# Norm statistics ahead of the gated products in two local-attention blocks, and the final residual moved into the last block's drain

**Profile.** One profiled execution on the slowest core, in us unless ns is written; L12 is line 12 of the kernel. 1 busy time (PEld: TensorE's weight loads), 2 busy tenths in 40 slices (PEclk: granted clock), 3 DMA queues, 4 the chain that ended last, 5 costly groups with the idle time before them and its releaser, 6 DMA issues. The chain is left out here.

```text
span 5028.6 us, 220082 instructions
## 1 busy us (share of the span) xinstructions
PE 4506.2 (90%) x82384; PEld 3378.9 (67%) x82384; DVE 3884.2 (77%) x8191; ACT 3169.0 (63%) x6718; POOL 2725.1 (54%) x3917
## 2 busy tenths in 40 slices
PE   3568949999999999999999999999998687999996
PEld 3556726777777777777777777777776454666665
DVE  6985567888888888888888888888886766777775
ACT  2004526777777777777777777777776445777775
POOL 0012136666666666766666766666664335555552
PEclk7988969999999999999999999999999688999998
DMA  2001134555555555555555555555553004444442
GB/s 78 1 1 33 40 85 124 145 139 143 140 145 138 139 142 137 143 134 151 135 149 132 151 137 146 135 147 136 147 136 97 11 13 110 116 111 117 116 113 76
DMA packets 704922, 564.46 MB, mean 112 GB/s; under 512 B 223492, under 2 KB 629864, under 8 KB 704008
## 3 DMA queue, kind: packets, MB, share of 16 engines
q1 hardware_dynamic: 691080, 537.36, 40.4%
q10 hardware_dynamic: 13312, 22.02, 1.4%
HBM read 359.38 MB, written 200.02 MB: 111 GB/s over the span
## 5 line engine op out<-in xcount | busy, mean ns | idle before, releaser
L2156 POOL TENSOR_TENSOR L_qk<-L_cos_part,L_sin_part 128x512 f32<-128x512 f32 x896 | 1128.3, 1273 | 98.1 <-DVE L_sin_part L2033 96.3
L1817 ACT ACTIVATE L_squares<-L_ps_q 128x512 f32<-128x512 f32 x896 | 534.9, 597 | 818.0 <-PE L_ps_q L1543 811.7
L1543 PE MATMUL L_ps_q<-L_w_qkv,L_xT 128*128 128x512 f32 x1792 | 980.0, 629 | 13.6 <-DVE L_sin_part L2033 10.3
L2147 POOL TENSOR_TENSOR L_qk<-L_qk,L_rnorm 128x1024 f32<-128x1024 f32 (+1 forms) x512 | 864.2, 1688 | 17.8 <-POOL L_rnorm L2130 0.5
L1579 PEld LDWEIGHTS L_ps_t<-L_ident,L_qk 128*128 128x128 f32 x3584 | 447.0, 141 | 479.5 <-issue 380.0
L2032 DVE TENSOR_TENSOR L_cos_part<-L_ps_q,L_rot 128x512 f32<-128x512 f32 x896 | 610.9, 682 | 38.9 <-POOL L_rot L2166 30.9
L2033 DVE TENSOR_TENSOR L_sin_part<-L_ps_q,L_rot 128x512 f32<-128x512 f32 x896 | 610.9, 682 | 0.0
L2034 DVE TENSOR_REDUCE L_sumsq<-L_squares 128x8 f32<-128x512 f32 x896 | 606.7, 677 | 0.0
L2124 POOL TENSOR_TENSOR L_nw_a<-L_rnorm 128x32 f32<-128x32 f32 (+1 forms) x256 | 59.5, 232 | 907.1 <-ACT L_rnorm L1847 907.0
L1579 PE MATMUL L_ps_t<-L_ident,L_qk 128*128 128x128 f32 x3584 | 540.3, 273 | 5.3 <-POOL L_qk L2147 2.7
L1828 ACT ACTIVATE L_qkT<-L_ps_t 128x512 f32<-128x512 f32 x896 | 530.6, 592 | 15.5 <-PE L_ps_t L1579 15.5
(11 more groups left out here) (294 smaller groups left out, 8851.0 us busy)
## 6 DMA issues: line engine op xcount, KB each, us to landing
L_val<-v_rows SPq DMA_DIRECT2D x896, 260.0 KB, 3.9
v_rows<-L_val SPq DMA_DIRECT2D x384, 260.0 KB, 2.1
v_rows<-L_val SPq DMA_DIRECT2D x512, 65.0 KB, 2.0
L_rot_base<-in_rot SPq DMA_DIRECT2D x256, 128.0 KB
v_rows<-L_val SPq DMA_DIRECT2D x128, 130.0 KB, 2.1
L_x_in<-x_rows SPq DMA_DIRECT2D x512, 32.0 KB, 1.7
mid_rows<-z SPq DMA_DIRECT2D x256, 64.0 KB, 1.6
L_f_in<-mid_rows SPq DMA_DIRECT2D x256, 64.0 KB, 2.0
```

What stands on the lines that cost most here:

```text
L1543: nc.tensor.matmul(ps_q[j % 2][:, :], xT[:, parity(t), :], w_qkv[:, 0:2, 256 * j:256 * j + 256], start=True, stop=True).then_inc(S["proj_p ...
L1817: nc.scalar.activation(squares[:, j % 2, :], ps_q[j % 2][:, :], ACT.Square).then_inc(S["sq_done"], 1)
L2147: nc.gpsimd.tensor_tensor(v, v, r, ALU.mult).then_inc(S["normed"], 1)
L2156: nc.gpsimd.tensor_tensor(qk[:, t % 2, h, s, :], cos_part[:, j % 2, :], sin_part[:, j % 2, :], ALU.add).then_inc(S["added"], 1)
```

**Timings so far.**

| what | before |
|---|---|
| time, median of 3 runs | 5027.73 us (5026.0 to 5031.73) |
| span of the profiled execution | 5028.6 us |
| TensorE matmul (PE) busy | 4506.2 us, 90% |
| VectorE (DVE) busy | 3884.2 us, 77% |
| ScalarE (ACT) busy | 3169.0 us, 63% |
| GpSimd (POOL) busy | 2725.1 us, 54% |
| PE busy from 1700 to 2700 us (six-layer block) | 989.74 us of 1000, granted clock 1.00 |
| PE busy from 3950 to 4950 us (mostly two-layer block) | 885.23 us of 1000, granted clock 0.95 |
| PE busy from 5010 us to the end | 0.00 us |

**Computes.**

```python
def _layer(x, wqkv, qs, ksc, wo, lg, lb, w1, b1, w2, b2):
    h = shift_token(x)
    q, k, v = heads(split(h @ wqkv))
    q, k = l2norm(q) * qs, l2norm(k) * ksc
    q, k = rotary_xpos(q, k)
    x = x + merge(local_attention(q, k, v)) @ wo
    h = shift_token(x)
    mu, var = h.mean(-1, keepdims=True), h.var(-1, keepdims=True)      # the norm statistics
    h = (h - mu) / jnp.sqrt(var + 1e-05) * lg + lb
    a, g = split(h @ w1 + b1)
    return x + (a * gelu(g)) @ w2 + b2                                 # a * gelu(g): the gated products
...
h = _layernorm(x) * (1 + cb) + sb
x = x + gb * local_block(h)      # the residual; the last one of these is the output
```

**Modification.** Three things. In both blocks VectorE's list for the first half of a feed-forward step has the norm statistics (`deviations`) ahead of the gated products (`gated`), instead of behind them. The stage `residual_stage` is gone; in the drain of the two-layer block POOL scales and adds 15 of the 16 pairs of tiles, spread over the steps T = 0 to 8, each as soon as its group is finished, and SyncE stores each pair one step later. The last pair is scaled and added by VectorE after the last group's sum, and stored at the end.

```diff
@@ -725,33 +725,6 @@
                     sp.dma_start(x_rows[r:r + 512, :].rearrange("(t p) d -> p t d", p=128), z[:, 4 * g:4 * g + 4, :]).then_inc(stored[g % 2], 16)
                 for j in range(2):
                     sp.wait_ge(stored[j], 64)
-
-
-def residual_stage(nc, name, xr, mods, k0, z, out=None):
-
-    with ExitStack() as ctx:
-        sem = ctx.enter_context(stage_semaphores(nc, name))
-        scaled, added, stored = sem("scaled"), sem("added"), sem("stored")
-        with nc.Block() as block:
-            @block.sync
-            def _(sp):
-                if out is not None:
-                    for g in range(8):
-                        sp.wait_ge(added, g + 1)
-                        t = 4 * (g % 4)
-                        sp.dma_start(out[g // 4].rearrange("(t p) d -> p t d", p=128)[:, t:t + 4, :], xr[:, 4 * g:4 * g + 4, :]).then_inc(stored, 16)
-                    sp.wait_ge(stored, 128)
-
-            @block.vector
-            def _(dve):
-                for g in range(8):
-                    k = k0 + g // 4
-                    z4 = z[:, 4 * g:4 * g + 4, :]
-                    nc.vector.tensor_tensor(z4, z4, mods[:, k:k + 1, 5, :].to_broadcast([128, 4, 128]), ALU.mult).then_inc(scaled, 1)
-                for g in range(8):
-                    dve.wait_ge(scaled, g + 1)
-                    x4 = xr[:, 4 * g:4 * g + 4, :]
-                    nc.vector.tensor_tensor(x4, x4, z[:, 4 * g:4 * g + 4, :], ALU.add).then_inc(added, 1)
 
 
 def linear_block_stage(nc, xr, mods, z, x_rows, W, tables):
@@ -1126,7 +1099,7 @@
                         roots(1, g, 0 if live(g + 3) else 4, 8 if live(o) else 4, S["roots_b"])
 
 
-def local_block_stage(nc, name, depth, heads, window, x, x_rows, mid_rows, v_rows, weights, tables):
+def local_block_stage(nc, name, depth, heads, window, x, x_rows, mid_rows, v_rows, weights, tables, finish=None):
 
     U = heads // 2
     W = window
@@ -1229,7 +1202,9 @@
             "ss_done", "rotated", "max_done", "shifted", "rec_done", "att_done", "clamped", "mid_done", "bn_stats", "bn_eps", "bn_aggr", "var_done",
             "fact_done", "hidden_done", "new_done",
 
-            "rot_done", "added", "chain", "normed", "ln_chain")}
+            "rot_done", "added", "chain", "normed", "ln_chain",
+
+            "z_scaled", "x_final", "last_scaled", "last_final", "out_stored")}
         consts_in, zeroed = S["consts_in"], S["zeroed"]
         wq_in = [S["wq_in0"], S["wq_in1"]]
         wv_in = [S["wv_in0"], S["wv_in1"]]
@@ -1241,6 +1216,11 @@
         CONSTS = 16 * 6
         ZEROED = 8
         HEAD_START = 128
+        if finish is not None:
+            xr, gates_b, out = finish
+            scaled_z = sb("scaled_z", [128, 2, 256])
+        PAIRS = [(b, t) for b in range(2) for t in range(0, NP, 2)]
+        FINISH_AT = {0: (0, 1), 1: (2, 3), 2: (4, 5), 3: (6, 7), 4: (8, 9), 5: (10, 11), 6: (12,), 7: (13,), 8: (14,), 9: (15,)}
 
         @dataclass(frozen=True)
         class Tile:
@@ -1352,6 +1332,12 @@
 
             rows = v_rows[par, h, :, at:at + 260]
             return bass.AP(rows.tensor, rows.offset, [[ROW, 2 * W], [W * ROW, NB], [1, 260]])
+
+        def finished(n):
+
+            b, t = PAIRS[n]
+            tiles = slice(b * NP + t, b * NP + t + 2)
+            return b, t, x[:, tiles, :], xr[:, tiles, :]
 
         with nc.Block() as block:
 
@@ -1488,6 +1474,17 @@
                         sp.wait_ge(S["new_done"], groups_(k, t0))
                         sp.sem_inc(S["sp_turn"], 1)
                         sp.dma_start(x_rows[ds(row_of(k, t0) + 1, 256), :].rearrange("(t p) d -> p t d", p=128), x[:, ds(tile_of(k, t0), 2), :]).then_inc(S["new_stored"], 16)
+
+                def store_result(k, T):
+
+                    if finish is not None and isinstance(k, int) and k == HL:
+                        for n in FINISH_AT.get(T, ()):
+                            b, t, _, x_pair = finished(n)
+                            if n < 15:
+                                sp.wait_ge(S["x_final"], n + 1)
+                            else:
+                                sp.wait_ge(S["last_final"], 1)
+                            sp.dma_start(out[b].rearrange("(t p) d -> p t d", p=128)[:, t:t + 2, :], x_pair).then_inc(S["out_stored"], 16)
 
                 def emit(k, T, hf):
                     more = live(k, 0)
@@ -1509,8 +1506,12 @@
                             load_up(k)
                         if T == 9 and more:
                             load_down(k)
+                        store_result(k, T - 1)
 
                 bodies(sp, emit)
+                if finish is not None:
+                    store_result(HL, TAIL - 1)
+                    sp.wait_ge(S["out_stored"], 16 * 16)
                 sp.wait_ge(S["mid_stored"], 16 * NP * HL)
                 sp.wait_ge(S["new_stored"], HEAD_START + 16 * (NP // 2) * HL)
 
@@ -2096,6 +2097,16 @@
                         x_g = x[:, ds(tile_of(k, t0), 2), :].rearrange("p t d -> p (t d)")
                         nc.vector.tensor_tensor(x_g, ps_d, x_g, ALU.add).then_inc(S["new_done"], 1)
 
+                def finish_last(k, T):
+
+                    if finish is not None and isinstance(k, int) and k == HL and T == TAIL - 1:
+                        b, t, z_pair, x_pair = finished(15)
+                        dve.wait_ge(S["new_done"], HL * NP // 2)
+                        dve.wait_ge(S["x_final"], 14)
+                        nc.vector.tensor_tensor(scaled_z[:, 1, :].rearrange("p (t d) -> p t d", t=2), z_pair, gates_b[:, b:b + 1, :].to_broadcast([128, 2, 128]), ALU.mult).then_inc(S["last_scaled"], 1)
+                        dve.wait_ge(S["last_scaled"], 1)
+                        nc.vector.tensor_tensor(x_pair, x_pair, scaled_z[:, 1, :].rearrange("p (t d) -> p t d", t=2), ALU.add).then_inc(S["last_final"], 1)
+
                 def emit(k, T, hf):
                     normalise(k, T, hf)
                     shift(k, T, hf)
@@ -2105,10 +2116,11 @@
                         clamp(k, T)
                         add_output(k, T)
                     elif T % 2 == TO_UP % 2:
+                        deviations(k, T)
                         gated(k, T)
-                        deviations(k, T)
                     else:
                         add_group(k, T)
+                        finish_last(k, T)
 
                 bodies(dve, emit)
 
@@ -2186,6 +2198,19 @@
                         pool.wait_ge(S["ln_chain"], n(6))
                         nc.gpsimd.tensor_tensor(f_b[:, :], f_b[:, :], minus_one[:, :], ALU.mult).then_inc(S["ln_chain"], 1)
 
+                def finish_pairs(k, T):
+
+                    if finish is not None and isinstance(k, int) and k == HL:
+                        for n in FINISH_AT[T]:
+                            if n < 15:
+                                b, t, z_pair, x_pair = finished(n)
+                                mine = scaled_z[:, n % 2, :].rearrange("p (t d) -> p t d", t=2)
+                                pool.wait_ge(S["new_done"], groups_(HL - 2 + b, t))
+                                wait(pool, S["x_final"], n - 1)
+                                nc.gpsimd.tensor_tensor(mine, z_pair, gates_b[:, b:b + 1, :].to_broadcast([128, 2, 128]), ALU.mult).then_inc(S["z_scaled"], 1)
+                                pool.wait_ge(S["z_scaled"], n + 1)
+                                nc.gpsimd.tensor_tensor(x_pair, x_pair, mine, ALU.add).then_inc(S["x_final"], 1)
+
                 def emit(k, T, hf):
                     if hf == 0:
                         refine(k, T)
@@ -2198,6 +2223,8 @@
                         scaled_table(k, T)
                     for s in range(NS):
                         add_parts(k, T, hf, s)
+                    if hf == 1:
+                        finish_pairs(k, T)
 
                 pool.wait_ge(zeroed, ZEROED)
                 bodies(pool, emit)
@@ -2219,8 +2246,8 @@
         names = dict(qkv="Wqkv", out="Wo", w1="W1", w2="W2", b1="b1", b2="b2", ln_g="ln_g", ln_b="ln_b", q_scale="q_scale", k_scale="k_scale")
         local_block_stage(nc, "L0", 6, 16, 32, z, x_rows, mid_rows, v_rows[0], {k: t["L0_ffn_" + v] for k, v in names.items()}, t)
         linear_block_stage(nc, xr, mods, z, x_rows, {k[8:]: v for k, v in t.items() if k.startswith("L1_attn_")}, t)
-        local_block_stage(nc, "L1", 2, 8, 64, z, x_rows, mid_rows, v_rows[1], {k: t["L1_ffn_" + v.lower()] for k, v in names.items()}, t)
-        residual_stage(nc, "res1", xr, mods, 2, z, out)
+        local_block_stage(nc, "L1", 2, 8, 64, z, x_rows, mid_rows, v_rows[1], {k: t["L1_ffn_" + v.lower()] for k, v in names.items()}, t,
+                          finish=(xr, mods[:, 2:4, 5, :], out))
 
 
 def rotary_table(window, n=2048, dim=64):
```

**Effect.** Run time went down by 0.68%.

| | before | after |
|---|---|---|
| time, median of 4 runs each | 5026.86 us | 4993.28 us (4992.82 to 4995.96) |
| ratio, 95% interval | | 0.9932 (0.9920 to 0.9943) |
| span of the profiled execution | 5028.6 us | 4991.6 us |
| DVE busy | 3884.2 us | 3948.9 us |
| POOL busy | 2725.1 us | 2750.8 us |

The kernel is 33.6 us faster; the forecast was 4986 us, with a range of 4967 to 5009 us. VectorE, which lost fourteen instructions, is busy 65 us longer: some of its operations must have become slower. (In the profile after, VectorE's lines have numbers one higher than before, TensorE's and ScalarE's too; POOL's are twelve higher.)

What follows compares the result with a forecast made beforehand. TensorE was taken to set the pace in both local blocks. Savings of 25 + 6 + 3 + 12 = 46 us, less 4 us for slack, led to a forecast of 4986 us, range 4967 to 5009 us.

Steps and rivals of the forecast that it cites:

- 4 us had been left off the sum for slack: Whole kernel: 4 us taken off the 46 us sum of savings, for slack that is taken up elsewhere.
- TensorE waited for the reciprocal because the statistics stood in front of it: Both local blocks, output transposes: statistics delay the reciprocal by 0.97 us; TensorE waits 26.9 us and 8.1 us for its result.
- The statistics, 0.97 us long, fit into the 0.98 us for which VectorE waits for the gate: Every second tile step: moved statistics fill VectorE's idle gap before the gated products, which hardly move.
- 25 us from the six-layer block: Six-layer block, 96 groups: three quarters of TensorE's 33.5 us scaled wait at the output transposes is saved.
- 6 us from the two-layer block and 3 us in the two drains: Two-layer block: 6 us of an 8.6 us scaled wait; drains: norm chain about 1 us earlier in a few groups.
- 12 us at the end: After the last group's sum: 13.1 us to the last residual addition shrink to about 1.1 us, saving 12 us.
- The forecast's way to a slower kernel, products that start later and cost 0.3 us in each group: 128 groups: short gap or late statistics rows delay the products, giving 5054 us with the end's gain; chance of slower 0.03.

**Why the forecast of the time held and its largest term did not.**

The main cause of the measured 33.6 us is a sum of three gains, in the two traces 8.3 us in the six-layer block, 12.5 us in the two-layer block with its drain, and 14.0 us at the end (the traced executions are 37.0 us apart, the medians 33.6 us); with the order alone changed the kernel gained 18 us (5008.72 us), with the residual's move alone 11 us (5015.46 us). The forecast was 4986 us; 4993.28 us was measured. That they lie 7 us apart is in part luck: in the traces the six-layer block ahead of its drain fell nearly 18 us short of its term, the drains and the end gave almost 7 us more than theirs, and 4 us had been left off the sum for slack.

- **TensorE waited for the reciprocal because the statistics stood in front of it: right.** With the statistics ahead, TensorE's waits for the scaled attention output fell from 77 to 10 places over most of the six-layer block, and from 30 to 5 in the two-layer block.
- **The statistics, 0.97 us long, fit into the 0.98 us for which VectorE waits for the gate: wrong, and this is the step that failed.** In their new place they took 1.51 us in a steady group (2403.07 to 2404.58 us of the trace). VectorE's addition of the epsilon to the variance, two elements per partition with both operands in SBUF, rose from 168 to 689 ns on average, as it now falls into POOL's rotary additions and ends when the running one of them ends (both at 2404.65 us). Of its 128 places 120 took over 250 ns, and in each of these it ended within 30 ns of the end of a POOL instruction. By the Trainium skill, page "SBUF — State Buffer", section "Who interferes with whom", a VectorE instruction with two SBUF inputs contends with a GpSimd instruction that reads SBUF, and the second to issue blocks until the first is done; the trace agrees with that. The products thus began late, with no idle time left in front of them (81.9 us before, 0.0 after), and TensorE's weighted values, which wait for the first of them, with them. So most of TensorE's wait only moved to another place. In a steady group, before and then after, the weighted values (L1700, L1701) start 0.65 us and 0.95 us behind the first of the scores, and the output transposes (L1598, L1599) 0.81 us and 0.44 us behind the transposes ahead of them:

```profile
2440.23 0.84 PE L1677 MATMUL L_ps_s<-L_qkT 64*32 64x64 f32 x64
2440.88 0.85 PE L1700 MATMUL L_ps_o<-L_val,L_probsT 64*32 64x65 f32 x64
...
2442.62 0.60 PE L1579 MATMUL L_ps_t<-L_ident,L_qk 128*128 128x128 f32 x4
2443.43 0.63 PE L1598 MATMUL L_ps_t<-L_ident,L_att 128*128 128x128 f32 x4 [0.21 <-DVE L_att L2003]
```

```profile
2436.67 0.84 PE L1678 MATMUL L_ps_s<-L_qkT 64*32 64x64 f32 x64
2437.62 0.85 PE L1701 MATMUL L_ps_o<-L_val,L_probsT 64*32 64x65 f32 x64
...
2439.36 0.60 PE L1580 MATMUL L_ps_t<-L_ident,L_qk 128*128 128x128 f32 x4
2439.80 0.60 PE L1599 MATMUL L_ps_t<-L_ident,L_att 128*128 128x128 f32 x4
```

  Over 95 groups of the six-layer block, from the start of the matmul ahead to the start of the first matmul that waits, the step to the output transposes went from 44.8 to 12.7 us in sum, and the step to the weighted values from 3.8 to 32.6 us.
- **25 us from the six-layer block: wrong in size, three times too large.** 8.3 us came in the traces, 1.1 us of it in its drain (8 to 13 us by the runs with the old order in it; with the old order put back there alone the kernel took 5005.66 us), about 0.09 us in a usual group (period 32.52 to 32.43 us). The wait that the term was read from did go, by 32.1 us in the sums above (the forecast's 33.5 us for it is scaled by the 77 waits seen; by the 85 groups of that stretch it is 30.4 us); what it left out is the 28.8 us that came back in front of the weighted values. That the little addition took the rest was tested: with a reduction in its place, which has one SBUF operand and took 157 ns amid the same additions, the group's period was 32.27 us, the two steps of TensorE summed to 12.7 and 6.2 us, the block took 3035.1 us, 23.7 us less than before, and the kernel 4980.41 us. So the term comes near to what an order of work without that wait gives. Another explanation of the small gain, that ScalarE's work behind the Gelu holds the group at its length, falls by the same run.
- **6 us from the two-layer block and 3 us in the two drains: the first right, the second too small.** Up to its last drain, which begins at the third group of the last sequence, the two-layer block went from 650.5 to 644.7 us, so 5.8 us; a part of TensorE's old wait came back in front of the input transposes (2.4 to 15.6 us). The last drain gave 6.7 us (90.2 to 83.5 us) and the six-layer block's 1.1 us. In one stretch of that drain 4.1 us were gained with TensorE's clock granted in full (2.4 GHz) where it had been at 0.76 on average before, part of the time at 2.4 and part at 1.2 GHz; in the stretch ahead TensorE was busy 20.2 of 23.7 us before and 21.0 of 23.8 us after, both at 1.00. Most of the drain's gain is the order's all the same. With the order alone changed the drain took 85.3 us at a mean granted clock of 0.92, and with both changes but the old order in the six-layer block 86.0 us at 0.90, close to the 0.89 of the kernel before; with the residual's move alone it took 90.6 us at 0.89. So 4 to 5 us of the 6.7 us came with the order; the other 2 us came in the traced execution of the changed kernel, whose drain had 0.96, and what kept the clock up there was not tested. The windows before and after:

```profile
4968.30:4989.60 21.30, 14.34 (x104) 12.08 (x104) 6.14 (x21) 8.43 (x17) 1.36 (x7) 0.76 0.09 23
```

```profile
4950.30:4967.50 17.20, 10.76 (x104) 8.67 (x104) 6.27 (x21) 8.40 (x17) 5.02 (x13) 1.00 0.17 46
```

  (Start:end, length, then busy us and instructions of TensorE, its weight loads, VectorE, ScalarE and POOL, granted clock, DMA share, GB/s.)
- **12 us at the end: right, 14.0 us came.** The additions took what was forecast: from the last group's sum to the last addition 13.1 us became 0.92 us (4987.22 to 4988.14 us). Two more came behind it: from the last addition to the end 5.35 us became 3.46 us. One pair's store is left to issue there in place of a train of eight, and the last issue ended 0.61 us after the last addition in place of 1.80 us. The residual in the drain cost nothing: with it alone the two-layer block took 740.6 us, against 740.7.
- **The forecast's way to a slower kernel, products that start later and cost 0.3 us in each group: the later start happened**, by about 0.44 us in the group's median, measured from the start of TensorE's up projection. Yet the usual group became shorter, since the reciprocal, freed of the statistics, came 0.13 us earlier after all and the wait in front of the output transposes, 0.37 us in a group, was gone.

**What to carry to other kernels.**

A stretch of idle time is no free place until it is checked what the other engines do in it: an operation that was short while POOL rested can stand behind POOL's running one in its new place, however few elements it has. Look at each moved instruction's operands, and turn one with two SBUF operands into one with a single one where POOL works beside it. Before moving work past a wait, ask which of the pacing engine's other waits the move lengthens: here one wait of 0.37 us in a group was traded for one of 0.31 us. When a forecast sums several terms, cut both traces at the same landmarks and compare term by term, as a sum can hold while its largest term is off by three times.

**What the runs showed of the hardware that was not expected.**

A two-element addition on VectorE took 161 ns in the median before and 719 ns after (up to 1074 ns) in the six-layer block, where POOL's additions run beside it in its new place; a reduction of the same numbers took 156 to 160 ns in that place. The trace of the kernel before already held the sign. VectorE's `L_nw_x`, a maximum of two SBUF tiles with 16 or 32 values per partition, started while POOL was running in all its 256 places, and its times spread from 175 to 1212 ns (shortest, median, longest; then the first and the last start):

```profile
L2043 DVE TENSOR_TENSOR L_nw_x<-L_sumsq,L_tiny x256: 175/672/1212, 713.4 to 4949.6; 128x32 f32<-128x32 f32 x96, 128x16 f32<-128x16 f32 x32
```

And VectorE's loop has a price at its jump back: 2.3 to 2.8 us idle in every turn of the other kernels. With the addition split into two operations of one element, eight instructions more in the body, it was 3.55 to 3.9 us in the six-layer block and 4.8 to 4.9 us in the two-layer block, which took more than the shorter groups gave (5013.06 us for that kernel). Why eight instructions do that was not tried.
